# Swapping scatter and gather in GpSimd's tile loop of a routed expert layer

## The diff under test

In each step of the loop over tiles GpSimd now issues the scatter of tile t and then the gather of tile t + 4, in place of the gather and then the scatter. The four gathers ahead of the loop and all waits inside `gather` and `scatter` are as they were.

```diff
             def tile(t, par):
+                if tile_is(t):
+                    scatter(t, par)
                 if tile_is(t + 4):
                     gather(t + 4, par)
-                if tile_is(t):
-                    scatter(t, par)
             tiles(pool, tile)
```

## The computation

```python
x = x + xcond(layernorm(x), ctx, ctx, klen)          # attention, softmax over keys
# ffn on layernorm(x):
probs = softmax(x @ Wr + br)
top_vals, top_idx = top_k(probs, 3)
ew = softmax(top_vals)
for e in range(12):
    sel = top_idx == e
    mask = sel.any(axis=-1)
    w_e = sum(where(sel, ew, 0)) / max(sel.sum(), 1)  # one number per expert
    h = relu(x @ w1[e] + b1[e])                       # 256 -> 640
    h = h @ w2[e] + b2[e]                             # 640 -> 256
    out = out + mask[..., None] * (w_e * h)
phi = sigmoid(relu(out.mean(axis=1) @ Wp1 + bp1) @ Wp2 + bp2)
x = x + out * (1.0 - (phi > 0.7) * 0.8)
```

## Baseline

| what | us |
|---|---|
| median of 3 runs (lowest, highest) | 628.02 (626.77, 628.55) |
| span of the profiled execution | 626.7 |
| TensorE busy / VectorE / ScalarE / GpSimd | 468.4 / 385.2 / 282.9 / 325.2 |
| scatter instructions (line 529), 70 of 1600 ns | 112.0 busy, 50.6 idle before them |
| gather instructions (line 516), 70 of 1100 ns | 77.0 busy, 47.3 idle before them |
| from 460 to 580: TensorE busy, GpSimd busy | 103.64, 76.99 of 120.00 |
| from 580 to 600: TensorE busy, GpSimd busy | 0.49, 6.42 of 20.00 |
| start of GpSimd's last scatter instruction | 588.87 |
| starts of the first scatter of the last three tiles | 573.38, 580.20, 587.01 |

### Profiler output for the unedited kernel

How to read it: one execution, slowest core, us unless ns; L and a number is a source line. 1 busy time by engine, 2 the same in 40 slices (tenths; PEclk the granted TensorE clock), 3 DMA queues, 4 the chain that set the end, 5 groups by cost and what they waited for, 6 DMA issues and landing times.

```text
span 626.7 us, 14199 instructions
## 1 busy us (share of the span) xinstructions
PE 468.4 (75%) x3820; PEld 265.4 (42%) x3821; DVE 385.2 (61%) x787; ACT 282.9 (45%) x562; POOL 325.2 (52%) x377
## 2 busy tenths in 40 slices
PE   0587888777789896028998888889888888888060
PEld 0122333333333333026766666566665566665020
DVE  4759898998999675985554444444444434444134
ACT  2277776767766453004444443344433444333001
POOL 4145444445553113456666766666667666664403
PEclk9999888999989899557999999999999999999675
DMA  6777776877884311302234333333333343333374
GB/s 203 219 217 191 211 228 191 227 204 215 228 229 127 112 60 51 111 18 77 43 60 67 59 59 59 60 65 60 58 63 62 59 67 57 60 62 41 54 248 134
DMA packets 75383, 72.32 MB, mean 115 GB/s; under 512 B 7519, under 2 KB 69915, under 8 KB 75227
## 3 DMA queue, kind: packets, MB, share of 16 engines
q1 hardware_dynamic: 58747, 50.47, 27.9%
q0 software_dynamic: 13440, 18.36, 18.1%
q10 hardware_dynamic: 3168, 3.15, 1.5%
HBM read 45.54 MB, written 26.35 MB: 115 GB/s over the span
## 4 chain that ended last, share of the span: by engine, by line
DMA 26%; issue 20%; DVE 18%; PE 14%; POOL 13%; SPq 4%; POOLq 2%; ACT 1%; DVEq 1%; ACTq 0%
DMA acc<-prob,sidx 19%; POOL prob L516 6%; PE bank L1051 5%; POOL acc L529 5%; DVE negm L718 3%; PE bank L1025 2%; DVE att L785 2%; PE bank L1036 2%; DMA qkop<-negmT 2%; DMA qkop<-acc 2%; DVE prob L841 2%; POOL sidx L525 1%; PE bank L1163 1%; SPq L334 1%; DVE mixed L706 1%
## 5 line engine op out<-in xcount | busy, mean ns | idle before, releaser
L662 ACT ACTIVATE hid<-bank,b1T 128x256 f32<-128x256 f32 x175 | 78.4, 468 | 158.9 <-PE bank L1163 156.1
L529 POOL DMA_INDIRECT acc<-prob,sidx x70 | 112.0, 1600 | 50.6 <-issue 40.6
L1163 PE MATMUL bank<-prob,w1s 128*128 128x256 f16 x1050 | 122.3, 275 | 10.3 <-issue 9.7
L954 DVE TENSOR_TENSOR mixed<-hid,wstage 128x768 f16<-128x768 f32 x70 | 58.0, 828 | 115.0 <-ACT wstage L670 115.0
L1179 PE MATMUL bank<-w2s,wstage 128*128 x350 | 115.8, 380 | 5.7 <-issue 3.9
L1163 PEld LDWEIGHTS bank<-prob,w1s 128*128 x1050 | 100.4, 98 | 28.2 <-issue 15.5
L516 POOL DMA_INDIRECT prob<-xn,gidx x70 | 77.0, 1100 | 47.3 <-issue 40.9
L718 DVE TENSOR_REDUCE negm<-bank 128x2 f16<-128x512 f32 x128 | 85.1, 676 | 24.1 <-PE bank L1025 22.2
L1181 PE MATMUL bank<-w2s,mixed 128*128 x350 | 95.4, 273 | 0.0
L590 ACT ACTIVATE prob<-bank 128x512 f32<-128x512 f32 x128 | 75.5, 590 | 35.3 <-PE bank L1036 34.2
L1025 PE MATMUL bank<-qkop 64*128 64x256 f16 x256 | 54.6, 299 | 28.3 <-DVE negm L718 13.8
(11 more groups left out here) (155 smaller groups left out, 582.0 us busy)
## 6 DMA issues: line engine op xcount, KB each, us to landing
wstage<-L_ffn_w SPq DMA_DIRECT2D x24, 640.0 KB, 4.8
qkop<-qk_parts SPq DMA_DIRECT2D x64, 128.0 KB, 4.1
acc<-hid SPq DMA_DIRECT2D x34, 128.0 KB, 3.4
qk_parts<-parts SPq DMA_DIRECT2D x16, 256.0 KB, 3.2
qk_parts<-parts SPq DMA_DIRECT2D x32, 128.0 KB, 2.7
ctx_k<-ctx SPq DMA_DIRECT2D x16, 128.0 KB, 2.9
ctx_v<-ctx SPq DMA_DIRECT2D x16, 128.0 KB, 2.8
xn<-xn2hl SPq DMA_DIRECT2D x16, 128.0 KB, 3.3
```

The costliest lines, as they stand in the source:

```text
L529: g.indirect_dma_start(out=acc_dram[h], out_offset=bass.IndirectOffsetOnAxis(ap=sidx[par][:, h:h + 1], axis=0), in_=y[:, par, h, :], in_of ...
L662: a.activation(hid[:, c, :], bank[c][:, 0:SLOTS], ACT.Relu, bias=b1T[:, bass.ds(e, 1), c], scale=1.0 / WS).then_inc(hid_ready, 1)
L954: v.tensor_tensor(hid_lo[:, par, first_c:last_c, :], hid[:, first_c:last_c, :], hid_hi[:, par, first_c:last_c, :], ALU.subtract).then_inc( ...
L1163: mm = t.matmul(dst, w1s[:, bass.ds(e, 1), wp, k, c * 128:(c + 1) * 128].squeeze(1), xT[:, par, xp * KC + k, :], start=(i == 0), stop=(i = ...
```

## A guess before measuring

GpSimd was taken as barely the limit at 8.64 us a tile; a two-tile ring at 9.53 would then bind. 28 us lost over 32 tiles, 2 to 3 back, net about 26 slower: 654 us, range 641 to 666.

## On the chip

Slower: a run takes 9.2% more time than it did.

The changed kernel takes 686.18 us (median of 4 runs, 682.84 to 689.33), the kernel before beside it 628.28 (626.77 to 630.06). The ratio is 1.092, interval 1.087 to 1.097: slower by 9%, 58 us. I had predicted 654 with a range to 666; the direction was right, the size half of what came.

A forecast was written before the change was run, and what follows sets the result against it.

The forecast's parts named there:

- The main cause: Tile stage: the gather of tile t + 4 stands behind y of tile t, closing a binding two-tile ring, 9.53 us each.
- No instruction is added; the pairing moves: GpSimd's loop: same instructions, still alternating; gather of tile t + 4 follows scatter of tile t, before that of t - 1.
- the size of the ring: Tile stage, outputs through y, scatter, gather and turn back to outputs: 19.06 us for two tiles, 9.53 each.
- From the turn to the end of the outputs: TensorE's turn, hidden layer and output matmuls in the two-tile ring: 8.14 us.
- From the end of the outputs to the scatter: Ring step: 1.40 us until the first half of y is ready, plus about 0.4 for the wake-up.
- From the first scatter to the second gather: GpSimd's part of the two-tile ring, first scatter to second gather: 6.14 us.
- From that gather to the turn: Ring step from the second gather's issue to TensorE's turn of the gathered rows: 2.98 us.
- The pace of before: Tile stage before the change: GpSimd's 8.64 us a tile, exceeded by 0.89 over 32 tiles, 28 us lost.
- The gain at the end: After the last tiles: GpSimd no longer behind, so the last scatter follows y sooner, 2 to 3 us back.
- The way out: Not-slower case: outputs to turn at most 9.1 us, not 10.9; GpSimd's 8.64 stays the pace, about 625 us; faster 0.04, same 0.04.

## Afterwards

### Why the prediction was wrong in size

**The main cause was named rightly.** GpSimd works in order; for each tile it has two gather and two scatter instructions, and a tile's turn is TensorE's transposing of the gathered rows. With the scatter of tile t ahead of the gather of tile t + 4, that gather waits until `y` of tile t is computed, and TensorE needs that gather two tiles later. This ring over two tiles, 20.59 us long, sets the pace, 10.3 us a tile, where GpSimd's own 8.64 us a tile did before. From the turn of tile 2 to that of tile 34 the kernel took 329.5 us in place of 269.4. With the order of the change kept and the wait for `y` alone taken away (the scatter adding other rows), the same stretch took 269.45 us and the kernel 621.5 us, not 686.2: the whole loss hangs on that wait, and none on the order by itself.

**"No instruction is added; the pairing moves" was right.** With scatter first, but five tiles gathered ahead, so that the gather of tile t + 5 follows the scatter of tile t, the kernel took 626.1 us, the kernel before beside it 629.0 (ratio 0.998, interval 0.994 to 1.002).

**The step that failed is the size of the ring: 19.06 us predicted, 20.59 measured.** The 1.53 us count 16 times between the turns of tiles 2 and 34, 24.5 us. Term by term:

- From the turn to the end of the outputs I took 8.14 us from the trace of before, at a granted clock of 1.00; the even tiles there average 8.02. It measured 8.88, 0.74 more than the term, 12 us in all. A new wait of 3.8 to 5.1 us in every second tile lets the clock fall to its lower level (1.2 GHz of 2.4), and the tile after it shows 0.81 or 0.82, in two tiles less: this cost was nowhere in the sum. With matmuls that nobody reads filling that wait, the clock stayed at 1.00, the step took 8.05 us and the kernel 677.1 us. So about 0.8 us of the ring, 13 us of the loss, is clock.
- From the end of the outputs to the scatter I took 1.80 us, of which 0.4 was an estimate for GpSimd's wake-up from a semaphore. Before the change GpSimd waited there only once, at the first scatter of all, which starts 2.07 us after the outputs (298.98 to 301.05); I did not use that row. In the changed kernel it measured 2.37. In the ring whose outputs end at 463.13 it is 1.38 until the first half of `y` is ready, as I had said, and 0.96 from there to the scatter at 465.48. The term was short by 0.57 us, 9 us in all.
- From the first scatter to the second gather: 6.47 and not 6.14, 5 us in all. Half of the rings have 6.2 to 6.3, the others 6.5 to 6.9; why is not tried. From that gather to the turn: 2.87 and not 2.98, 2 us the other way.

**The pace of before was mis-sized as well.** I set 9.53 against 8.64 us a tile for 32 tiles, which takes 276.5 us for the stretch before. That product was the mistake. It took 269.4, since the first tiles ran at TensorE's pace (turns at 298.82, 305.79, 312.76: 6.97 us apart) until GpSimd's lag reached them. The ring binds from its first turn. That is 7.1 us more to lose. 24.5 and 7.1 make 31.6: with them the 28.5 us that I had summed become the 60.1 measured.

**The gain at the end was smaller.** I gave 2 to 3 us; from the turn of tile 34 to the last scatter it is 26.84 us in place of 28.49, 1.65 back. (Before, TensorE had been idle for 9.1 us at the last scatter, from 579.80 to 588.87, and not for some 8.)

**The slope is shown by itself.** With the second half of the scatter moved behind the gather, each half waiting only for its own predecessor, the ring measured 18.60 us on its mean and the kernel 647.2: 2 us out of each of the 16 rings, 32 us out of the 32 tiles. The same move with both waits left in front took 711.6 us, since GpSimd then stood 2.5 us in each tile for the landing of the half it had just issued.

The way out that I gave against my forecast, a ring short enough to leave GpSimd's 8.64 us the pace, would have needed at most 9.1 us from the outputs to the turn; it is 11.7 (2.37 + 6.47 + 2.87).

What stays open is a part of the middle of the stage, the rings whose first scatter is of tile 18 to 23: they took 20.9 to 22.6 us, where nearly all others took 20.1 to 21.0. Two things add up there. The scatter of tile 18 starts 3.30 us after the outputs, where 2.35 is usual, with "issue" as the releaser; it does so too with the filling matmuls (3.31) and with the moved half of the scatter (3.28), so it is not chance, but what it waits for was not tried. The waits behind it are longer, 5.1 us, and after them TensorE stays at the lower clock for longer: the granted clock is 0.70 and 0.77 in the next two even tiles, and turn to outputs takes 10.09 and 9.25 us. With the waits filled the same tiles have 1.00 and take 8.10 and 8.09, so this part is the clock again. A third wait of 5.0 us, ahead of the turn at 539.44, is followed by 0.81, so what keeps the clock low for longer after the other two is not shown.

### What to carry to other kernels

On an in-order engine that both feeds a loop and drains it, count how many tiles lie between a drain's wait and the feed issued behind it: the ring's length divided by that number must stay under the loop's pace, and one tile of lead can carry the whole loss: here gathering five tiles ahead in place of four, in the slow order, gave 626.1 us and not 686.2. When a change makes an engine wait where it did not, price the handover and the tile after it by rows taken after such a wait, at that clock, since durations from a trace without the wait are too short. And do not multiply the difference of two steady paces by all tiles: the first ones may not have been bound at all.

### What the runs showed of the hardware

- GpSimd needed 0.96 us from `y` ready to the start of the scatter that waited for it. The chain of waits of the changed kernel has most of it as time of the queue ahead of the instruction, "issue" and the short POOLq pieces:

```profile
464.67 0.03 POOLq L529
464.70 0.55 issue
465.25 0.03 POOLq L221
465.28 0.05 issue
```

  In one later tile the same piece is 1.50 us, and the scatter starts 3.3 us after the outputs (483.47 to 486.77):

```profile
485.05 1.50 issue
486.55 0.03 POOLq L221
```

- A gather's instruction takes 1.04 us, and its rows are there 2.8 us after its start; the view of the gathered tile in the changed kernel says:

```profile
DMA to landing us min/median/max: 2.7/2.8/2.9
```

  The Trainium skill, "Perfetto Trace Analysis", section "DMA Instruction — SWDGE (GPSIMD)", says that the end of such an instruction is the end of the writing of descriptors, not of the movement. The trace agrees: whoever adds the 1.04 us to a chain in place of the 2.8 has it too short by 1.8.
- The landing was no later with the scatter ahead of the gather: from the second gather's start to the turn that waited for it, it was 2.87 us in the changed kernel and 2.98 in the kernel before (462.72 to 465.70).
- A wait of some 4 us on TensorE, repeated in every second tile, took the granted clock of the stage from 1.00 to 0.91; filling 3.2 us of each wait with matmuls brought it back to 1.00.
